# A cross-attention and feed-forward kernel: the first loads reordered, and pieces of work moved to other slots

**Profile.** How to read it: one execution, slowest core, us unless ns; L and a number is a source line. 1 busy time by engine, 2 the same in 40 slices (tenths; PEclk the granted TensorE clock), 3 DMA queues, 4 the chain that set the end, 5 groups by cost and what they waited for, 6 DMA issues and landing times.

```text
span 453.7 us, 7985 instructions
## 1 busy us (share of the span) xinstructions
PE 377.6 (83%) x3036; PEld 289.3 (64%) x3036; DVE 257.4 (57%) x507; ACT 169.7 (37%) x360; POOL 131.4 (29%) x128
## 2 busy tenths in 40 slices
PE   2886699598899998899998989879988999995441
PEld 0475468468777877787876977769974544553220
DVE  2373966330589941469952188872266524315996
ACT  1143445433144433225434125454013112117993
POOL 1100333501134301023421023370025312124875
PEclk9998899989899999989999999999999999996555
DMA  6772004000001000000100000200877000010333
GB/s 231 263 190 58 0 1 159 2 0 1 1 1 31 36 2 1 0 0 0 65 0 0 0 1 1 94 0 2 339 287 311 0 1 1 0 38 0 93 90 108
DMA packets 6563, 27.36 MB, mean 60 GB/s; under 512 B 1159, under 2 KB 1287, under 8 KB 5247
## 3 DMA queue, kind: packets, MB, share of 16 engines
q1 hardware_dynamic: 6526, 26.90, 17.4%
HBM read 23.58 MB, written 3.28 MB: 59 GB/s over the span
## 4 chain that ended last, share of the span: by engine, by line
PE 64%; DVE 14%; ACT 8%; issue 6%; DMA 5%; POOL 2%; SPq 1%; ACTq 0%; DVEq 0%; POOLq 0%
PE ps_mm L455 38%; PE ps_heads L587 5%; PE ps_mm L783 4%; PE ps_heads L835 3%; PE ps_heads L811 3%; DMA a_arena<-in_wg 3%; ACT c_arena L1185 2%; DVE probs_t L1349 2%; DMA wkv_arena<-in_wk 2%; PE ps_pv L601 2%; ACT kv_arena L1194 2%; PE ps_heads L573 2%; DVE st L1387 1%; DVE kv_arena L1351 1%; PE ps_tr L470 1%
## 5 line engine op out<-in xcount | busy, mean ns | idle before, releaser
L1738 POOL TENSOR_TENSOR kv_arena<-kv_arena,probs_t 100x720 f32<-100x720 f32 x32 | 44.5, 1390 | 109.9 <-DVE probs_t L1364 108.8
L1349 DVE TENSOR_REDUCE probs_t<-ps_heads 100x8 f32<-100x720 f32 x32 | 28.9, 902 | 46.1 <-PE ps_heads L573 46.0
L991 ACT ACTIVATE kv_arena<-kv_arena 100x720 f32<-100x720 f32 x32 | 25.6, 800 | 71.1 <-DVE kv_arena L1351 71.1
L455 PE MATMUL ps_mm<-c_arena,wkv_arena 128*128 128x360 f32 x128 | 43.4, 484 | 1.0 <-DMA wkv_arena<-in_wk 1.0
L1706 POOL TENSOR_TENSOR ctx_l<-c_arena,ctx_h 128x360 fp32r<-128x360 f32 x16 | 14.2, 894 | 84.0 <-ACT ctx_h L969 84.0
L455 PEld LDWEIGHTS ps_mm<-c_arena,wkv_arena 128*128 128x128 f32 x128 | 24.1, 197 | 13.4 <-issue 1.7
L587 PE MATMUL ps_heads<-ident,kv_arena 100*90 100x100 f32 x256 | 27.6, 251 | 4.9 <-DVE kv_arena L1351 4.9
L587 PEld LDWEIGHTS ps_heads<-ident,kv_arena 100*90 100x90 f32 x256 | 24.2, 124 | 9.9 <-POOL kv_arena L1738 3.7
L1351 DVE TENSOR_TENSOR kv_arena<-ps_heads,probs_t 100x720 f32<-100x720 f32 x32 | 29.0, 908 | 1.1
L932 ACT ACTIVATE t_arena<-ps_mm,half_gate_b 128x400 f32<-128x400 f32 x16 | 9.5, 592 | 53.0 <-PE ps_mm L455 30.4
L1000 ACT ACTIVATE kv_arena<-ps_heads 90x800 f32<-90x800 f32 x32 | 26.7, 833 | 6.4 <-PE ps_heads L587 5.4
(11 more groups left out here) (184 smaller groups left out, 887.8 us busy)
## 6 DMA issues: line engine op xcount, KB each, us to landing
w_arena<-in_d SPq DMA_DIRECT2D x1, 4096.0 KB, 12.6
kv_arena<-in_d SPq DMA_DIRECT2D x1, 4096.0 KB, 14.9
out<-kv_arena SPq DMA_DIRECT2D x16, 200.0 KB
c_arena<-in_ctx_tail SPq DMA_DIRECT2D x4, 720.0 KB, 5.4
x<-in_x SPq DMA_DIRECT2D x1, 2400.0 KB
wkv_arena<-in_wk SPq DMA_DIRECT2D x1, 1024.0 KB, 10.4
a_arena<-in_wq SPq DMA_DIRECT2D x1, 1024.0 KB, 13.1
stage<-in_wv SPq DMA_DIRECT2D x1, 1024.0 KB, 14.3
```

Of the source, the lines that this page charges most:

```text
L455: mm = pe.matmul(bank[0:rows, 0:cols], lhs, rhs, start=(n == 0), stop=(n == len(mats) - 1))
L991: act.activation(w, w, ACT.Exp, scale=SCALE).then_inc(raised, 1)
L1349: dve.tensor_reduce(mx, heads, AX_X, ALU.max).then_inc(maxed, 1)
L1738: pool.tensor_tensor(w, w, inv, ALU.mult).then_inc(divided, 1)
```

**Old kernel.**

- time, median of 3: 456.5 us (456.04 to 459.79)
- profiled execution, its own time: 455.55 us
- its span: 453.7 us
- granted TensorE clock, mean: 0.935
- busy: PE, DVE, ACT, POOL: 377.6, 257.4, 169.7, 131.4 us

**Reference program.**

```python
# x (16, 100, 512), ctx (16, 361, 512), mask (16, 361); 16 heads of 32
def xattn(h, ctx, mask, norm_w, wq, wk, wv, wo, wg):
    h = rmsnorm(h, norm_w)
    q, k, v = heads(h @ wq.T), heads(ctx @ wk.T), heads(ctx @ wv.T)
    attn = softmax(where(mask, q @ k.T * HD ** -0.5, -inf))
    return sigmoid(h @ wg.T) * ((attn @ v) @ wo.T)

def ffn(x, ...):
    thought = layer_norm(x)[:, -1, :] @ agg_w + agg_b
    for _ in range(4):
        t = gelu(layer_norm(thought) @ d1_w + d1_b)
        thought = thought + (t @ d2_w + d2_b)
    broadcast = (thought @ bc_w + bc_b)[:, None, :]
    return layer_norm(x + sigmoid(x @ gate_w + gate_b) * broadcast)

x = x + xattn(layernorm(x), ctx, mask, ...)
x = x + ffn(layernorm(x), ...)
```

**Modification.** Ahead of the jump only the mask is loaded; the x rows of the first group, then ctx, wk, ident, wq, vecs and pick follow behind it. wg gets a buffer of its own (in `o_arena`) and its load waits for nothing; it stands ahead of the rest of x. TensorE warms with 8 products in place of 18, turns the first x rows into four banks, and does it around the first key product. wq's high part moves from VectorE to ScalarE. In group 0 two v products and two g products come earlier. Some v, g and k products are done in two halves with other work between them. VectorE's `gate_output` of the first chunks and `statistics` of the next group move forward, `statistics1` to the end of a group; GpSimd's `rstd_of` moves ahead of the wo split, and ScalarE and GpSimd place the splits of wg and fg otherwise. Left out of the diff: the bank passed to `turn_x`, `keep_x_high` and `keep_x`, the arguments `first` and `last` passed on by `project_k` and `project_v`, and the part for all keys, which does not run.

```diff
@@ -28,7 +28,7 @@
 EPS_LN, EPS_IN = 1e-5, 1e-6
 MASKED = -1e30
 ALIVE = -5e29
-HEAT = 18
+HEAT = 8
 
 
 class Geometry:
@@ -148,6 +148,7 @@
             sb(n, [L, GB]) for n in ("o_sum", "o_minus", "o_squares", "o_var", "o_rstd"))
 
         wk = wkv_arena[:, 0:KD * D].rearrange("p (k n) -> p k n", k=KD)
+        wg_raw, _ = (o_arena[:, i * KD * D:(i + 1) * KD * D].rearrange("p (k n) -> p k n", k=KD) for i in range(2))
         agg, bc = (o_arena[:, i * KD * D:(i + 1) * KD * D].rearrange("p (k n) -> p k n", k=KD) for i in range(2))
         wq_h, wq_l, wg_h, wg_l = parts_at([("wq_h", D), ("wq_l", D), ("wg_h", D), ("wg_l", D)], at_w)
         wo_h, wo_l = parts_at([("wo_h", D), ("wo_l", D)], at_o)
@@ -164,7 +165,7 @@
             [("ctx_h0", P), ("ctx_l0", P), ("ctx_h1", P), ("ctx_l1", P)], at_stage)
 
         a_raw = a_arena[:, 0:KD * D].rearrange("p (k n) -> p k n", k=KD)
-        split = {"wq": (a_raw, wq_h, wq_l, True), "wg": (a_raw, wg_h, wg_l, True),
+        split = {"wq": (a_raw, wq_h, wq_l, True), "wg": (wg_raw, wg_h, wg_l, True),
                  "wv": (stage, wv_h, wv_l, False),
                  "wo": (stage, wo_h, wo_l, False), "fg": (stage, fg_h, fg_l, False)}
         d1 = w_arena[:, :].rearrange("p (k n) -> p k n", k=KD)
@@ -216,6 +217,7 @@
         ps_tr = ctx.enter_context(nc.psum_tensor("ps_tr", [P, 512], F32))
 
         hid_bank = [ps_pt[:, 0, :], ps_pv]
+        open_bank = [ps_tr, ps_pv, ps_pt[:, 0, :], ps_pt[:, 1, :]]
         back_bank = [ps_mm[0], ps_mm[1], ps_tr, ps_pt[:, 0, :]]
 
 
@@ -367,9 +369,8 @@
 
             def load_rest(geo):
                 load_w("wv", stage[:, :, :])
+                load_w("wg", wg_raw)
                 load_x(GB, B - GB, x_rest_loaded)
-                sp.wait_ge(low_made["wq"], KD)
-                load_w("wg", a_raw)
                 for dst, name in ((pn_vecs, "pn_vecs"), (d1b, "d1b")):
                     sp.dma_start(dst[:], a[name]).then_inc(row_loaded, 16)
 
@@ -379,16 +380,15 @@
                 load_w("wo", stage[:, :, :])
 
             sp.dma_start(mask_any[:, :], a["mask"][:, 0:HEAD_ROWS]).then_inc(mask_loaded, 16)
-            for b in range(GB):
-                load_x(b, 1, x_first_loaded[b])
-            sp.dma_start(ident[:, :], a["ident"]).then_inc(ident_loaded, 16)
-            sp.dma_start(pick[:, :], a["pick"]).then_inc(pick_loaded, 16)
-
             def attend(geo):
+                for b in range(GB):
+                    load_x(b, 1, x_first_loaded[b])
                 load_ctx(geo, 0)
                 load_w("wk", wk)
+                sp.dma_start(ident[:, :], a["ident"]).then_inc(ident_loaded, 16)
+                load_w("wq", a_raw)
                 sp.dma_start(vecs[:, :, :], a["vecs"]).then_inc(vecs_loaded, 16)
-                load_w("wq", a_raw)
+                sp.dma_start(pick[:, :], a["pick"]).then_inc(pick_loaded, 16)
                 load_mask_row(geo)
                 load_rest(geo)
                 with sp.Fori(1, NG * geo.lots) as i:
...
@@ -637,79 +637,95 @@
                 pe.wait_ge(heat_made, 1)
                 for _ in range(HEAT):
                     pe.matmul(ps_s[:, 0, :], heat[:, 0:P], heat[:, :], start=True, stop=True)
+                turn_x(0, 0, open_bank[0])
+                turn_x(0, 1, open_bank[1])
                 project_k(tail, 0, 0)
-                turn_x(0, 0)
-                project_k(tail, 0, 1)
-                turn_x(0, 1)
-                turn_x(0, 2)
-                project_k(tail, 0, 2)
-                turn_x(0, 3)
-                project_k(tail, 0, 3)
+                turn_x(0, 2, open_bank[2])
+                turn_x(0, 3, open_bank[3])
+                for m in range(1, KD):
+                    project_k(tail, 0, m)
                 for m in range(KD):
                     project_q(0, m)
 
                 def body(g, last):
 
-                    mm_uses[:] = [("q", KD - 1), ("q", KD)] if is_first(g) else [("q", KD * g + KD - 1),
-                                                                                 ("q", KD * g + KD)]
+                    mm_uses[:] = [("q", KD * g + KD - 1), ("q", KD * g + KD)]
                     if is_first(g):
                         batch_scores(g, 0)
                         project_v(tail, g, 0)
+                        project_v(tail, g, 1)
+                        batch_scores(g, 1)
+                        project_g(g, 0)
+                        turn_half(g, 0, 0)
+                        project_g(g, 1, 0, 8)
+                        turn_half(g, 0, 1)
+                        project_g(g, 1, 8)
+                        mix_batch(g, 0)
                     else:
                         pe.wait_ge(mix_kept, GB * g)
                         project_o(g - 1, 0)
                         batch_scores(g, 0)
                         for m in range(1, KD):
                             project_o(g - 1, m)
-                    for b in (1, 2):
+                    for b in (2,) if is_first(g) else (1, 2):
                         batch_scores(g, b)
-                        if not (is_first(g) and b == 1):
-                            project_v(tail, g, 2 * b - 2)
+                        project_v(tail, g, 2 * b - 2)
                         if not is_first(g):
                             turn_back(g - 1, 2 * b - 2)
                         turn_half(g, b - 1, 0)
-                        project_v(tail, g, 2 * b - 1)
+                        project_v(tail, g, 2 * b - 1, 0, 8)
                         turn_half(g, b - 1, 1)
                         if not is_first(g):
                             turn_back(g - 1, 2 * b - 1)
+                        project_v(tail, g, 2 * b - 1, 8)
                         mix_batch(g, b - 1)
                     batch_scores(g, 3)
-                    project_g(g, 0)
-                    turn_half(g, 2, 0)
-                    if last:
-                        pe.wait_ge(x1_ready, GB * g)
-                        turn_x2(0, 0)
-                    project_g(g, 1)
-                    turn_half(g, 2, 1)
-                    if last:
-                        turn_x2(0, 1)
-                    project_g(g, 2)
-                    mix_batch(g, 2)
-                    if last:
-                        turn_x2(0, 2)
-                    project_g(g, 3)
-                    if last:
-                        turn_x2(0, 3)
+                    if is_first(g):
+                        project_g(g, 2)
+                        turn_half(g, 2, 0)
+                        project_g(g, 3, 0, 8)
+                        turn_half(g, 2, 1)
+                        project_g(g, 3, 8)
+                        mix_batch(g, 2)
+                    else:
+                        project_g(g, 0)
+                        turn_half(g, 2, 0)
+                        if last:
+                            pe.wait_ge(x1_ready, GB * g)
+                            turn_x2(0, 0)
+                        project_g(g, 1)
+                        turn_half(g, 2, 1)
+                        if last:
+                            turn_x2(0, 1)
+                        project_g(g, 2)
+                        mix_batch(g, 2)
+                        if last:
+                            turn_x2(0, 2)
+                        project_g(g, 3, 0, 8)
+                        if last:
+                            turn_x2(0, 3)
+                        project_g(g, 3, 8)
                     n = g + 1
                     if not last:
 
                         project_k(tail, n, 0)
                         turn_half(g, 3, 0)
-                        turn_x(n, 0, None if is_first(g) else g - 1)
+                        turn_x(n, 0, ps_tr, None if is_first(g) else g - 1)
                         project_k(tail, n, 1)
                         turn_half(g, 3, 1)
-                        turn_x(n, 1)
+                        turn_x(n, 1, ps_tr)
                         project_k(tail, n, 2)
-                        turn_x(n, 2)
+                        turn_x(n, 2, ps_tr)
                         mix_batch(g, 3)
-                        project_k(tail, n, 3)
-                        turn_x(n, 3)
+                        project_k(tail, n, 3, 0, 2)
+                        turn_x(n, 3, ps_tr)
+                        project_k(tail, n, 3, 2)
                         for m in range(KD):
                             project_q(n, m)
                     else:
 
+                        turn_half(g, 3, 0)
                         gate(0, 0)
-                        turn_half(g, 3, 0)
                         turn_x2(1, 0)
                         gate(0, 1)
                         turn_half(g, 3, 1)
...
@@ -905,6 +921,8 @@
 
                 raw, high, _, scaled = split[name]
                 act.wait_ge(w_loaded[name], 16)
+                if name == "wo":
+                    act.wait_ge(low_made["wg"], KD)
                 if scaled:
                     act.wait_ge(vecs_loaded, 16)
```

(225 more changed lines are left out.)

2 lines of the change are left out of this document (1 added, 1 removed).

**Forecast.** The prediction took TensorE to bound the kernel through the attention groups, with only its idle time to win: 456.5 - 16 + 2.5 = 443 us, 8 times in 10 between 435 and 451.

**Effect.** Run time went down by 6.9%.

The kernel took 426.04 us (median of 4, 424.89 to 427.14) against 456.75 us before (456.04 to 459.79): a ratio of 0.931, 95% interval 0.927 to 0.935. The profiled execution took 427.14 us with a span of 425.3 us (before: 455.55 and 453.7).

A forecast was written before the change was run, and what follows sets the result against it.

The forecast's parts named there:

- Gate outputs: Later groups, ahead of the o products: of 5.7 us of TensorE waiting, the earlier gate output returns about 3.
- The three waits of the first group: First group, TensorE's waits of 4.20 (last q), 3.53 (shifted scores of batch 1), 4.61 us (normalised rows): about 10 us back.
- the last two terms: First group: about 2.5 us back at the first shifted scores of batch 1, 4.3 at the next group's normalised rows.
- The q products: Later groups: of 5.1 us before the q products, the last turn between the last k's halves returns about 3.
- The opening: Before the first q products: later x rows against wq's split shared by ScalarE and VectorE; start unchanged, within 3 us either way.
- The deduction for new waits: 2.5 us taken off the gain for waits that surface behind the removed ones.
- the 13.5 forecast net: Whole kernel: 16 us back, all on the path, with 2.5 us taken off for waits that surface.

**Why the prediction was right in direction and too small.**

**Main cause.** TensorE's products are almost the same before and after; the change took away waits of TensorE, and with them the spells of lower clock that followed them. Between the first q product and the last o products TensorE's idle time fell from 31.7 to 6.8 us (24.9 us), and the busy time of those products by 6.8 us, with the granted clock of the first group going from 0.92 to 1.00. The opening became 3.8 us longer, and the part behind the attention 0.5 us shorter. That makes the 28.4 us by which the spans differ. Three single steps show it: with VectorE's gate outputs alone moved back the kernel took 436.6 us in place of 426.0, with GpSimd's rstd alone moved back 431.6 us, and with the order of the first group alone moved back 429.4 us. The prediction failed in its sum: it gave the clock and the waits ahead of the mixes nothing, and the gate outputs too little.

**Gate outputs: the term was too small.** The prediction saw the 5.7 us that TensorE waited ahead of the o products and gave the earlier gate output 3 us of them. All 5.7 us went: the first gate output is now ready while TensorE still makes the scores. Moved back alone it costs 10.6 us: 5.7 of wait and, in three groups, 1.55 us of slower products.

**The clock was left out of the sum.** The prediction priced each wait at its length. The profile before already showed 0.92 in the first group and 0.98 in the two loop groups, and o products of 376 ns on average, where they take 349 after the change. That idle time makes the clock fall was shown by filling it: with the gate outputs moved back and eight unread products put into each wait, the 24 o products behind it took 4.64 us in place of 6.2, and the kernel 432.4 us in place of 436.6. In such a fall the granted clock reads 0.50 (from 109 to 111 us, with the waits unfilled), the lower of its two levels: 1.2 GHz in place of 2.4. The Trainium skill, "TensorE: Matmul & The Clock Gate", section "What's actually happening", says that a clock gate, set by how busy TensorE has been lately, is released by activity; the filled run agrees. Not each wait is followed by a fall: in the kernel before, the 1.8 us ahead of the o products in the last group were not (24 products in 4.64 us).

**The mixes were missed.** TensorE also waited 5.5 us in all ahead of the mixes, for ScalarE to copy the turned probabilities. The prediction had no term for it. The halves of v and g now stand there, and 0.6 us is left:

```profile
L601 PE MATMUL ps_pv<-kv_arena 90*32 90x100 f32 x512 | 14.3, 252 | 5.5 <-ACT kv_arena L1000 5.5
```

```profile
L601 PE MATMUL ps_pv<-kv_arena 90*32 90x100 f32 x512 | 14.4, 252 | 0.6 <-ACT kv_arena L1018 0.5
```

The first row is of before, the second of after, both from the first q to the last o: count, busy time, mean ns of one, idle time before. What the halves won was read from the two traces and not tried alone.

**The three waits of the first group were right, one of them without effect.** 3.2, 2.5 and 4.3 us were expected back; 3.5, 3.5 and 4.6 came at the places named, with 1.03 us new at the second turn. The idle time of the group from its first scores fell by 9.1 us, where the last two terms had 6.8. But the first scores start 0.27 us later than before: the 3.5 us were used up by the opening. With only the load of wg put back two executions took 427.0 and 428.9 us, hardly outside the 424.9 to 427.1 of the kernel after, so a gain from the early wg is not shown.

**The q products were about right.** Of the 5.1 us ahead of them 3 were expected back, and 3.4 came. The waits for the last turned row, 1.31 us in each of three groups, are gone; the other 1.2 us belong to the opening and are now 1.6. This was read from the traces and not tried alone.

**The opening was called even and lost 3.8 us.** (In the trace of the kernel after and those of four runs that keep its first loads and its load of wg it lost 2.9 to 3.9 us.) The prediction looked for the loss at x and wk. wk landed at 17.0 us in place of 15.4, but TensorE's first turn waited for `ident`, 64 KB issued behind ctx and wk, which landed at 17.2 us; the rows to be turned were ready at 15.3. So TensorE starts 2.0 us later (17.4 us, where the first key product was at 15.4). Another 2.2 us are the clock, which the prediction left out here too: the first eight key products take 4.92 us in place of 2.69, behind eight warming products and a wait of 6.13 us, where before there were 18 and a wait of 0.96 us. With the x rows, ident and pick loaded ahead of the jump again, the first turn is at 14.43 us, the first q product at 29.12 us (33.20 after the change, 29.41 before), and the kernel takes 422.8 us. So this part of the change made the kernel slower, and the early start of the warming products (7.64 us in place of 9.34) bought nothing. Whether `ident` or wk cost more, and what 18 warming products would have saved, was not tried.

**The deduction for new waits was about right.** 2.5 us were taken off. The waits that are new or longer come to 2.9 us: 0.67 and 1.03 us at two turns of the first group, and at two turns of the last group 1.44 us in place of 0.87 and 2.17 in place of 1.52. The loop groups gained 6.4 us each and the last group only 2.1: 3.1 us of idle time, less 1.0 us of slower products, as the clock fell behind its longest wait. Two stretches of the kernel after show it (length; busy time and count of PE, PEld, DVE, ACT and POOL; granted clock, DMA share, GB/s):

```profile
272.00:276.00 4.00, 1.83 (x13) 1.50 (x12) 3.93 (x6) 0.52 (x2) 2.39 (x3) 1.00 0.00 0
276.00:280.00 4.00, 4.00 (x21) 3.85 (x18) 2.25 (x4) 1.84 (x3) 1.70 (x2) 0.58 0.02 4
```

In the first of them VectorE is busy for 3.93 of 4.00 us and TensorE idles for 2.2 us; in the second its clock is down. In the loop groups nothing new surfaced: TensorE idles for 0.06 us in 64.8.

**The sum.** In terms of the span: the idle time gave 11.4 us more than the 13.5 forecast net (5.0 of it at the mixes, 2.7 at the gate outputs, 1.6 at the three waits of the first group), the clock 6.8 us that had no term, the opening took 3.8 us that had none, and the rest gave 0.5 us: 28.4. Moved back alone, the gate outputs cost 10.6 us, GpSimd's rstd 5.5 and the order of the first group 3.4; the first loads moved back won 3.3. Together that is 16 us of the 30.7. The remainder, the halves of chunks and the statistics among it, was not taken apart by runs.

**What to carry to other kernels.**

Where TensorE bounds a stage, list every wait ahead of it, down to the short ones that recur in each group, and see which step in another engine's fixed order ends each: a consumer that frees a bank should stand ahead of work that only needs to be done some time. Price such a wait at its length plus the slower products behind it, when the profile shows a granted clock below 1.00 there. And when loads are put into a new order, look for the smallest of them that the first instruction needs: the first turn stood 2.1 us behind its ready rows, for 64 KB that were issued behind 1.7 MB and landed 0.2 us after them.

**What was not expected of the hardware.**

Two normalisations on VectorE, each 0.5 us long in the kernel before, took 6.98 us together in the kernel after, the second of them 6.53 us, and ended 0.3 us after GpSimd's split of wo did. The timeline of VectorE and GpSimd:

```profile
75.96 6.98 DVE L1284 TENSOR_SCALAR normed<-x,mv,rstd 100x512 f32<-100x512 f32 x2
...
77.70 4.95 POOL L1757 TENSOR_TENSOR wo_l<-stage,wo_h 128x512 fp32r<-128x512 f32 x4
...
270.00 3.84 DVE L1435 TENSOR_SCALAR normed<-x,mean,rstd 100x512 f32<-100x512 f32 x1
...
271.02 2.53 POOL L1757 TENSOR_TENSOR fg_l<-stage,fg_h 128x512 fp32r<-128x512 f32 x2
```

With the rstd moved back behind that split, the same two normalisations ran after it and took 1.00 us. VectorE counts as busy for all of the 6.98 us. In each loop group one normalisation took 1.61 us and ended 0.3 us after a GpSimd divide. The Trainium skill, "GPSIMD Engine Reference", section "1. Specifications", says that the SBUF interfaces of GpSimd are shared with VectorE and that they contend when a VectorE instruction is in a two-port mode or has two SBUF inputs; the 6.98 us beside GpSimd's work and the 1.00 us without it agree with such a contention; in which mode the normalisation runs no trace shows. Here it cost little (TensorE's 1.03 us at the second turn). In the last group a normalisation of 3.84 us stands beside the splits of fg that the change moved there (the last two rows), where the same one took 1.35 us before. The chain of waits leads from it to TensorE's longest wait in that group, 2.17 us; a run without the moved splits was not made.
